# Expert tiles: GpSimd only issues gathers and scatters; row numbers on VectorE, slot entries loaded twice by the sync engine

## The chip, the cores and the metric

The kernel runs on one core of one Trainium2 chip. The metric is the device time of one execution in microseconds; the time before is the median of 3 runs. One further execution was taken with the hardware profiler, and all rows below come from that one.

## The reference, cut to what matters

16 sequences of 512 tokens, 1024 wide, go through a cross-attention block and then through a mixture of 32 experts, of which each token uses 8. The change lies in the second part:

```python
T, D, M = 16 * 512, 1024, 384
x2d = layernorm(x).reshape(T, D)
routing_weights, selected_experts = top_k(softmax(x2d @ gate_kernel), 8)
routing_weights = routing_weights / sum(routing_weights, axis=-1)
sort_idx = argsort(selected_experts.reshape(-1))
sorted_inputs = take(x2d, sort_idx // 8)                  # rows in the order of the experts
w0 = ragged_dot(sorted_inputs, gate_proj, group_sizes)    # (rows, 1024) x (1024, 384)
w1 = ragged_dot(sorted_inputs, up_proj, group_sizes)
expert_out = ragged_dot(silu(w0) * w1, down_proj, group_sizes)   # (rows, 384) x (384, 1024)
output = sum over a token's 8 experts of expert_out * routing_weights
x = x + output
```

## The kernel before, in words

A first stage does attention, the router, and writes for each expert a table of slots in device memory: a slot entry is a pair (token row, routing weight). A short stage then plans tiles of up to 512 slots of one expert each. The third stage, `experts_stage`, which the change edits, runs one loop over the tiles. A tile t needs:

- its 512 slot entries;
- its 512 token rows, gathered from device memory into `xg` by 16 indirect transfers that GpSimd (POOL) issues. A row number for each quarter of a token row is first computed from the entries (`gather_row`). There is one `xg`, so tile t+1 is gathered only after VectorE has transposed tile t out of it into `xT`;
- the gate, up and down weights of its expert, which the sync engine (SP) loads only when the expert changes (a condition on the transfer; 3 MB of gate and up in 8 transfers of 384 KB each, 1.5 MB of down in one);
- a split of rows, hidden values and weights into a high and a low part (`x_hi`/`x_lo`, `gu_hi`/`gu_lo`, `d_hi`/`d_lo`, `h_hi`/`h_lo`; high parts on ScalarE, low parts on VectorE), since each product is computed as three float32r products on TensorE;
- on TensorE 144 matmuls for gate and up (`gate_up`, L1408; 48 for each third j of the 384 hidden columns) and 72 for down (`down`, L1429);
- the eight half rows of output scaled by the routing weight, left halves by ScalarE (`left_rows`), right halves by VectorE (`right_rows`), and four scatters with addition into the output, issued by GpSimd.

Tiles come in three sizes. A full tile has 385 to 512 rows; a tile of at most 384 rows runs gate and up with 384 columns, one of at most 256 rows with 256 columns and half of the down products (`empty_group`, L1454, stands for the others). Only the last tile of an expert can be short, so a short tile is followed by a new expert.

Every engine runs its own program in its written order and waits on semaphores; nothing else sets the order. In the loop the five programs are one tile apart: while TensorE works on tile t, VectorE and ScalarE prepare tile t+1 (`tile(t+1)` of their programs) and GpSimd gathers tile t+2 and scatters tile t. VectorE's order within `tile(t)` is `down_lo` of t-1, `hidden(t-1, 0)`, transposes 0 to 3 of tile t (the first waits for all its gathers), `hidden(t-1, 1)`, transposes 4 to 7, `gate_up_lo(t, 0)` and `(t, 1)`, `hidden(t-1, 2)`, then `right_rows` between `gate_up_lo(t, 2)` and the eight `x_lo`. `hidden(t, j)` is the product of the two halves (L1342), a cast to the high part (L1345) and the low part (L1347). TensorE starts the down products of a tile with j = 0 and 1 of two groups, and needs `hidden(t, 2)` after 12 matmuls.

In GpSimd's loop before, `tile(t)` first waits for its own gathers, then `take(t-2)` waits for the scatters of tile t-3 to land and copies that tile's entries into `entry_now` (four copies, L1208), `keep(t-1)` copies the entries of tile t-1 aside (L1200), which lets SP reload `entry_in`; it waits for that load, computes `gather_row` (L1188), issues 16 gathers (L1193) and then the four scatters of tile t-2 (L1218). On SP, `load_entries(t)` waits for `keep(t-1)`, and `load_down(t-1)` stands behind it.

Of the kernel before, what the change touches and what calls it, by code (L numbers as in the profile page):

```python
# [19 lines left out]
I32 = mybir.dt.int32  # L20
# [1031 lines left out]
def experts_stage(nc, sb, sem, banks, sched_row, tiles_over, xn_dram, table, gate_proj, up_proj, down_v, out, *,  # L1052
# [21 lines left out]
    with mem:  # L1074
# [14 lines left out]
        rows_out = sb(mem, "rows_out", [P, Q, D], F32)  # L1089

        entry_in = sb(mem, "entry_in", [P, RUNS, 2], I32)
        entry_next = sb(mem, "entry_next", [P, RUNS, 2], I32)
        entry_now = sb(mem, "entry_now", [P, Q, 2], I32)
        quarter_no = sb(mem, "quarter_no", [P, 1], F32)
        gather_row = sb(mem, "gather_row", [P, RUNS], I32)
# [4 lines left out]

        gu_loaded, d_loaded, entry_loaded = sem("gu_loaded"), sem("d_loaded"), sem("entry_loaded")
        gathered, scattered = sem("gathered"), sem("scattered")
        quarter_made, rows_made, entry_taken, entry_kept = sem("quarter_made"), sem("rows_made"), sem("entry_taken"), sem("entry_kept")
        xt_ready, xt_hi, xt_lo = sem("xt_ready"), sem("xt_hi"), sem("xt_lo")
        guhi_ready, gulo_ready, dhi_ready, dlo_ready = sem("guhi_ready"), sem("gulo_ready"), sem("dhi_ready"), sem("dlo_ready")
        gu_done, silu_ready, h_ready, hhi_ready, hlo_ready = sem("gu_done"), sem("silu_ready"), sem("h_ready"), sem("hhi_ready"), sem("hlo_ready")
# [15 lines left out]
        @block.sync  # L1122
        def _(sp):
            def hold(semaphore, value):

                sp.wait_ge(semaphore, value)
                sp.sem_inc(fence["sp"], 1)

            def load_entries(t):
                first_row = sp.value_load(sched_row[0:1, bass.ds(4 * t, 1)], min_val=0, max_val=TABLE_PAD)  # L1130
                wait(sp, entry_taken, t)
                for k in range(KQ):
                    sp.dma_start(entry_in[k * QUAD:(k + 1) * QUAD, :, :].rearrange("r (q m) two -> r q (m two)", q=Q),  # L1133
                                 table[bass.ds(first_row, SLOT_ROWS), :].rearrange("(q r m) two -> r q (m two)", q=Q, r=QUAD)
                                 ).then_inc(entry_loaded, 16)

            def expert_of(t):

                e = sp.value_load(sched_row[0:1, bass.ds(4 * t + 1, 1)], min_val=0, max_val=E - 1)
                first = isinstance(t, int) and t == 0  # L1140
                only = {} if first else {"cond": sp.value_load(sched_row[0:1, bass.ds(4 * t + 2, 1)], min_val=0, max_val=1)}
                return e, only

            def load_gate_up(t):
                e, only = expert_of(t)
                wait(sp, gulo_ready, MC * t)
                for n, w in enumerate(weights_v):
                    for k in range(KQ):
                        sp.dma_start(gu_raw[k * QUAD:(k + 1) * QUAD, n, :, :],
                                     w[bass.ds(e, 1), k, :, :, :].rearrange("e r c m -> r (e c) m"), **only  # L1150
                                     ).then_inc(gu_loaded, 16)

            def load_down(t):
                e, only = expert_of(t)
                wait(sp, dlo_ready, MC * t)
                sp.dma_start(d_raw[:, :, :], down_v[bass.ds(e, 1), :, :, :].rearrange("e p c d -> p (e c) d"), **only
                             ).then_inc(d_loaded, 16)

            def tile(t):
                load_gate_up(t - 1)  # L1160
                load_entries(t)
                load_down(t - 1)
                hold(d_loaded, 16 * t)

            used = used_tiles(sp)
            load_entries(0)
            load_gate_up(0)
            load_down(0)
            load_entries(1)
            tiles_from(sp, 2, used, tile)  # L1170
            load_gate_up(used - 1)
            load_down(used - 1)
            hold(d_loaded, 16 * used)


        @block.gpsimd
        def _(pool):
            def hold(semaphore, value):

                if isinstance(value, int) and value <= 0:  # L1180
                    return
                pool.wait_ge(semaphore, value)
                pool.sem_inc(fence["pool"], 1)  # L1183

            def gather(t):

                hold(entry_loaded, 16 * KQ * (t + 1))
                pool.tensor_scalar(gather_row[:, :], entry_in[:, :, 0], float(KQ), quarter_no[:, :], ALU.mult, ALU.add  # L1188
                                   ).then_inc(rows_made, 1)
                hold(rows_made, t + 1)  # L1190
                hold(xt_ready, DC * t)
                for m in range(RUNS):
                    pool.indirect_dma_start(  # L1193
                        out=xg[:, m, :], out_offset=None, in_=quarter_rows,
                        in_offset=bass.IndirectOffsetOnAxis(ap=gather_row[:, m:m + 1], axis=0),
                        bounds_check=KQ * (T + SLOT_ROWS) - 1, oob_is_err=True).then_inc(gathered, 16)

            def keep(t):

                pool.tensor_copy(entry_next[:, :, :], entry_in[:, :, :]).then_inc(entry_taken, 1)  # L1200
                hold(entry_taken, t + 1)

            def take(t):

                hold(scattered, 16 * Q * t)
                for k in range(KQ):
                    quad = slice(k * QUAD, (k + 1) * QUAD)
                    pool.tensor_copy(entry_now[quad, :, :],  # L1208
                                     entry_next[quad, :, :].rearrange("r (q k) two -> r q k two", k=KQ)[:, :, k, :]
                                     ).then_inc(entry_kept, 1)  # L1210
                hold(entry_kept, KQ * (t + 1))

            def scatter(t):

                for q in range(Q):
                    hold(left_ready, Q * t + q + 1)
                    hold(right_ready, Q * t + q + 1)
                    pool.indirect_dma_start(  # L1218
                        out=out, out_offset=bass.IndirectOffsetOnAxis(ap=entry_now[:, q, 0:1], axis=0),
                        in_=rows_out[:, q, :], in_offset=None, bounds_check=T + SLOT_ROWS - 1, oob_is_err=True,  # L1220
                        compute_op=ALU.add).then_inc(scattered, 16)

            def tile(t):
                hold(gathered, 16 * RUNS * t)
                take(t - 2)
                keep(t - 1)
                gather(t)
                scatter(t - 2)

            used = used_tiles(pool)  # L1230
            for k in range(KQ):
                pool.memset(quarter_no[k * QUAD:(k + 1) * QUAD, :], float(k)).then_inc(quarter_made, 1)
            pool.wait_ge(quarter_made, KQ)
            gather(0)
            keep(0)
            hold(gathered, 16 * RUNS)
            gather(1)
            tile(2)
            tiles_from(pool, 3, used, tile)
            hold(gathered, 16 * RUNS * used)  # L1240
            take(used - 2)
            keep(used - 1)
            scatter(used - 2)
            take(used - 1)
            scatter(used - 1)
            hold(scattered, 16 * Q * used)


# [1 line left out]
        def _(act):  # L1250
# [23 lines left out]
            def left_rows(t, q):  # L1274
                act.wait_ge(down_done, OUT_GROUPS * t + NH * q + 1)
                if q == 0:
                    act.wait_ge(entry_kept, KQ * (t + 1))
                    wait(act, scattered, 16 * Q * t)
                act.activation(rows_out[:, q, 0:512], D_BANK[q][0][:, :], ACT.Copy,  # L1279
                               scale=entry_now[:, q, 1:2].bitcast(F32)).then_inc(left_ready, 1)  # L1280
# [31 lines left out]

        @block.vector
        def _(dve):
            def transpose_rows(t, c):
# [33 lines left out]
            def right_rows(t, q):  # L1349
                dve.wait_ge(down_done, OUT_GROUPS * t + NH * q + 2)  # L1350
                if q == 0:
                    dve.wait_ge(entry_kept, KQ * (t + 1))
# [4 lines left out]
            def tile(t):  # L1357
# [2 lines left out]
                hidden(t - 1, 0)  # L1360
                for c in range(DC // 2):
                    transpose_rows(t, c)
                hidden(t - 1, 1)
                for c in range(DC // 2, DC):
                    transpose_rows(t, c)
# [8 lines left out]
                        right_rows(t - 1, 1 + ROWS_AFTER.index(c))  # L1374

            used = used_tiles(dve)
            gate_up_lo(0, 0)
            for c in range(DC):
                transpose_rows(0, c)
                x_lo(0, c)  # L1380
            for j in range(1, MC):
                gate_up_lo(0, j)
# [112 lines left out]
```

## Time and profile before

| | |
|---|---|
| median of 3 runs | 10136.43 us (10128.39 to 10144.01) |
| the profiled execution | 10129.31 us, of which its span 10127.5 us |
| the stage of the experts (first to last gate-up matmul and what follows) | about 3247 to 10127 us of the span |
| tiles | 144 |
| busy in the span: TensorE, its weight loads, VectorE, ScalarE, GpSimd | 93%, 76%, 66%, 46%, 54% |

PE is TensorE's matmuls, PEld its weight loads, DVE VectorE, ACT ScalarE, POOL GpSimd, SPq the transfers that the sync engine issues. Times count from the start of the span. In a timeline, the first number is the start, the second the time from the first start to the last end of the merged instructions; the brackets give the engine's idle time before it and what ended it (gaps under 150 ns are not shown). Matmuls overlap: one takes 0.39 us, but the next starts 0.23 us later, so a gap shows as a larger distance between starts.

### The profile page before, as it was taken

The page shows a single profiled execution, that of the slowest core. Times are in us where ns is not written, and L with a number is a line of the kernel's source. Part 1 is how long each engine was busy: PE and PEld are TensorE (multiplying, and loading weights), DVE is VectorE, ACT ScalarE, POOL GpSimd, SP SyncE. Part 2 cuts the span into 40 slices and gives each one's busy share as a digit, 9 for nine tenths or more (in the row PEclk, how much of TensorE's full clock was granted, in tenths as well). Part 3 has the DMA queues.
Part 4 walks back from the last instruction along what each step waited for, and adds up shares of the span by engine and source line. Part 5 has one row for each costly group of instructions (what it writes and reads, how often), then busy time and mean ns, then how long its engine had stood idle before and what let it go on. Part 6 is the DMA issues. An engine that isn't in the chain of part 4 may idle for free.

```text
span 10127.5 us, 159470 instructions
## 1 busy us (share of the span) xinstructions
PE 9392.7 (93%) x44752; PEld 7659.3 (76%) x44753; DVE 6691.5 (66%) x11421; ACT 4631.5 (46%) x7714; POOL 5483.5 (54%) x5944
## 2 busy tenths in 40 slices
PE   7888888888886999999999999999999999999999
PEld 5666666666664778777788888888878878788887
DVE  7888888888885565665655565556655555655555
ACT  6776667676673333333333333333333333333333
POOL 2444344344344566666566656566566666566665
PEclk9999999999997999999999999999999999999999
DMA  1111111111111445544544554545545444544544
GB/s 74 35 39 39 35 37 37 35 41 35 35 37 53 103 107 117 111 110 107 111 103 104 123 113 110 109 103 128 109 107 112 103 110 100 124 109 107 118 107 90
DMA packets 415639, 883.44 MB, mean 87 GB/s; under 512 B 154833, under 2 KB 228561, under 8 KB 415058
## 3 DMA queue, kind: packets, MB, share of 16 engines
q0 software_dynamic: 209920, 604.72, 27.4%
q1 hardware_dynamic: 205266, 273.63, 9.6%
q8 instruction: 168, 2.75, 0.1%
q14 instruction: 285, 2.33, 0.1%
HBM read 1030.62 MB, written 375.92 MB: 139 GB/s over the span
## 4 chain that ended last, share of the span: by engine, by line
POOL 21%; issue 20%; DMA 13%; PE 11%; SPq 1%; DVE 1%; POOLq 1%; ACT 0%; DVEq 0%
POOL xg L1193 13%; DMA out_rows<-rows_out,entry_now 10%; PE bank L1408 6%; POOL out_rows L1218 5%; PE bank L1429 4%; POOL entry_now L1208 2%; DMA entry_in<-slot_table 2%; SPq L1133 1%; POOL gather_row L1188 1%; DVE xT L1319 0%; DMA xg<-xn_rows,gather_row 0%; DVE gu_lo L1330 0%; POOLq L1193 0%; POOL entry_next L1200 0%; POOLq L1183 0%
## 5 line engine op out<-in xcount | busy, mean ns | idle before, releaser
L1193 POOL DMA_INDIRECT xg<-xn_rows,gather_row x2304 | 2801.6, 1216 | 838.2 <-issue 808.0
L1408 PE MATMUL bank<-xT_hi,gu_hi 128*128 128x512 f32 (+2 forms) x6912 | 2598.3, 376 | 87.0 <-DVE xT_lo L1324 76.2
L1408 PE MATMUL bank<-xT_lo,gu_hi 128*128 128x512 f32 (+2 forms) x6912 | 2591.8, 375 | 0.0
L1408 PE MATMUL bank<-xT_hi,gu_lo 128*128 128x512 f32 (+2 forms) x6912 | 2591.7, 375 | 0.0
L1272 ACT ACTIVATE gated<-bank 128x512 f32<-128x512 f32 x432 | 258.3, 598 | 3220.5 <-PE bank L1408 3220.3
L1408 PEld LDWEIGHTS bank<-xT_hi,gu_hi 128*128 128x128 f32 x6912 | 1301.6, 188 | 333.4 <-issue 82.3
L1408 PEld LDWEIGHTS bank<-xT_hi,gu_lo 128*128 128x128 f32 x6912 | 1302.0, 188 | 227.8
L1408 PEld LDWEIGHTS bank<-xT_lo,gu_hi 128*128 128x128 f32 x6912 | 1302.2, 188 | 224.2
L1429 PE MATMUL bank<-d_hi,h_hi 128*128 128x512 f32 x3222 | 1285.0, 399 | 143.8 <-DVE h_lo L1347 143.6
L1429 PE MATMUL bank<-d_lo,h_hi 128*128 128x512 f32 x3222 | 1270.5, 394 | 0.0
L1429 PE MATMUL bank<-d_hi,h_lo 128*128 128x512 f32 x3222 | 1268.8, 394 | 0.0
L1342 DVE TENSOR_TENSOR h<-bank,gated 128x512 f32<-128x512 f32 x432 | 296.7, 687 | 1446.5 <-ACT gated L1272 1446.3
L1330 DVE TENSOR_TENSOR gu_lo<-gu_raw,gu_hi 128x2048 fp32r<-128x2048 f32 x432 | 971.1, 2274 | 184.8 <-ACT gu_hi L1261 184.8
L1319 DVE STREAM_TRANSPOSE xT<-xg 128x512 f32<-128x512 f32 x1152 | 716.9, 679 | 480.4 <-DMA xg<-xn_rows,gather_row 479.1
L1218 POOL DMA_INDIRECT out_rows<-rows_out,entry_now x576 | 906.3, 1573 | 203.6 <-issue 171.8
L400 ACT ACTIVATE probs<-bank,neg_max 128x512 f32<-128x512 f32 x1024 | 704.0, 688 | 632.1 <-DVE neg_max L530 631.0
L1208 POOL COPY entry_now<-entry_next 32x8 int32<-32x8 int32 x576 | 367.2, 638 | 1134.3 <-DMA out_rows<-rows_out,entry_now 1107.4
L1279 ACT ACTIVATE rows_out<-bank,entry_now 128x512 f32<-128x512 f32 x576 | 395.6, 687 | 1131.9 <-PE bank L1429 1053.2
L1354 DVE TENSOR_SCALAR rows_out<-bank,entry_now 128x512 f32<-128x512 f32 x576 | 430.9, 748 | 680.6 <-PE bank L1429 653.8
L1429 PEld LDWEIGHTS bank<-d_hi,h_hi 128*128 128x128 f32 x3222 | 615.1, 191 | 327.6 <-issue 204.3
L1261 ACT ACTIVATE gu_hi<-gu_raw 128x2048 fp32r<-128x2048 f32 x432 | 809.0, 1907 | 80.9 <-DMA gu_raw<-in_L_ffn_up_proj 80.9
L747 PE MATMUL bank<-ident,probs 128*128 128x128 f32 x4096 | 676.9, 291 | 167.1 <-DVE probs L541 164.6
(147 smaller groups left out, 16020.3 us busy)
## 6 DMA issues: line engine op xcount, KB each, us to landing
gu_raw<-in_L_ffn_gate_proj SPq DMA_DIRECT2D x576, 384.0 KB
gu_raw<-in_L_ffn_up_proj SPq DMA_DIRECT2D x576, 384.0 KB
d_raw<-in_L_ffn_down_proj SPq DMA_DIRECT2D x144, 1536.0 KB
xg<-xn_rows,gather_row POOLq DMA_INDIRECT x2304
x_t<-in_x SPq DMA_DIRECT2D x64, 512.0 KB
out_rows<-x SPq DMA_DIRECT2D x64, 512.0 KB, 2.6
xn_rows<-xn SPq DMA_DIRECT2D x64, 512.0 KB
entry_in<-slot_table SPq DMA_DIRECT2D x576, 4.0 KB, 1.6
```

Of the source, the lines that this page charges most:

```text
L400: act.activation(probs[h % 4][:, :], S_BANK[h % 2][:, :], ACT.Exp, bias=neg_max[:, h:h + 1], accum_out=row_sum[:, h:h + 1]).then_inc(exp_r ...
L747: last = nc.tensor.transpose(PT_BANK[h % 2][:, c * P:(c + 1) * P], probs[h % 4][:, c * P:(c + 1) * P], ident[:, :])
L1193: pool.indirect_dma_start(out=xg[:, m, :], out_offset=None, in_=quarter_rows, in_offset=bass.IndirectOffsetOnAxis(ap=gather_row[:, m:m + 1 ...
L1208: pool.tensor_copy(entry_now[quad, :, :], entry_next[quad, :, :].rearrange("r (q k) two -> r q k two", k=KQ)[:, :, k, :]).then_inc(entry_k ...
L1218: pool.indirect_dma_start(out=out, out_offset=bass.IndirectOffsetOnAxis(ap=entry_now[:, q, 0:1], axis=0), in_=rows_out[:, q, :], in_offset ...
L1261: act.activation(gu_hi[:, :, :, cols], gu_raw[:, :, :, cols].rearrange("p n c m -> p c n m"), ACT.Copy).then_inc(guhi_ready, 1)
L1279: act.activation(rows_out[:, q, 0:512], D_BANK[q][0][:, :], ACT.Copy, scale=entry_now[:, q, 1:2].bitcast(F32)).then_inc(left_ready, 1)
L1319: dve.transpose(xT[:, c, :].rearrange("p (m r) -> p m r", r=QUAD), xg[:, :, c * QUAD:(c + 1) * QUAD]).then_inc(xt_ready, 1)
L1330: dve.tensor_tensor(gu_lo[:, :, :, cols], gu_raw[:, :, :, cols].rearrange("p n c m -> p c n m"), gu_hi[:, :, :, cols].bitcast(F32), ALU.su ...
L1354: dve.tensor_scalar(rows_out[:, q, 512:1024], D_BANK[q][1][:, :], entry_now[:, q, 1:2].bitcast(F32), None, ALU.mult).then_inc(right_ready, 1)
L1408: last = nc.tensor.matmul(bank[:, 0:cols], w[:, c, n, j * P:(j + 1) * P], v[:, c, 0:cols], start=(c == 0 and w is gu_hi and v is xT_hi), s ...
L1429: last = nc.tensor.matmul(D_BANK[q][n][:, 0:cols], v[:, k, q * P:(q + 1) * P], w[:, k, n * 512:n * 512 + cols], start=(k == ks[0] == 0 and ...
```

## The change

`entry_next`, `take` and `keep` are gone, and with them all of GpSimd's arithmetic in the loop. `gather_row` is computed by VectorE, for tile t+1, right after the first transpose of tile t. SP's `load_entries(t)` waits for that (`rows_made`) instead of for GpSimd's copy. The entries that the eviction and the scatter need (`entry_now`) are loaded from the table a second time by SP, in four transfers of 32 partitions (`load_rows(t-2)`, behind `load_entries(t)` and ahead of `load_down(t-1)`), once the scatters of the tile before have landed. GpSimd's loop is 16 gathers and 4 scatters.

```diff
 SP:
+            def first_row_of(t):
+                return sp.value_load(sched_row[0:1, bass.ds(4 * t, 1)], min_val=0, max_val=TABLE_PAD)
             def load_entries(t):
-                wait(sp, entry_taken, t)
+                first_row = first_row_of(t)
+                wait(sp, rows_made, t)
...
+            def load_rows(t):
+                first_row = first_row_of(t)
+                wait(sp, scattered, 16 * Q * t)
+                for k in range(KQ):
+                    sp.dma_start(entry_now[k * QUAD:(k + 1) * QUAD, :, :],
+                                 table[bass.ds(first_row, SLOT_ROWS), :].rearrange("(q r m) two -> m r q two", q=Q, r=QUAD)[k, :, :, :]
+                                 ).then_inc(entry_kept, 16)
             def tile(t):
                 load_gate_up(t - 1)
                 load_entries(t)
+                load_rows(t - 2)
                 load_down(t - 1)
                 hold(d_loaded, 16 * t)
 GpSimd:
             def gather(t):
-                hold(entry_loaded, 16 * KQ * (t + 1))
-                pool.tensor_scalar(gather_row[:, :], entry_in[:, :, 0], float(KQ), quarter_no[:, :], ALU.mult, ALU.add
-                                   ).then_inc(rows_made, 1)
                 hold(rows_made, t + 1)
                 hold(xt_ready, DC * t)
...
-            def take(t):
-                hold(scattered, 16 * Q * t)
...
+            def scatter(t):
+                hold(entry_kept, 16 * KQ * (t + 1))
+                hold(scattered, 16 * Q * t)
                 for q in range(Q):
...
             def tile(t):
-                hold(gathered, 16 * RUNS * t)
-                take(t - 2)
-                keep(t - 1)
                 gather(t)
                 scatter(t - 2)
 VectorE:
+            def rows_to_gather(t):
+                dve.wait_ge(entry_loaded, 16 * KQ * (t + 1))
+                wait(dve, gathered, 16 * RUNS * t)
...
+                dve.tensor_scalar(gather_row[:, :], entry_in[:, :, 0], float(KQ), quarter_no[:, :], ALU.mult, ALU.add
+                                  ).then_inc(rows_made, 1)
...
                 for c in range(DC // 2):
                     transpose_rows(t, c)
+                    if c == 0:
+                        rows_to_gather(t + 1)
                 hidden(t - 1, 1)
```

On GpSimd, the loop before, from its top to the first scatter, with the semaphores that a row waits for in brackets:

```order
L1182 ISA [waits gathered]
L1208 COPY entry_now<-entry_next 32x8 [waits scattered]
L1208 COPY entry_now<-entry_next 32x8 x3
L1182 ISA
L1200 COPY entry_next<-entry_in 128x32 [waits entry_kept]
L1182 ISA [waits entry_taken]
L1188 TENSOR_SCALAR gather_row<-entry_in,quarter_no 128x16 [waits entry_loaded]
L1182 REGISTER_ALU [waits rows_made]
L1193 DMA xg<-xn_rows,gather_row 128x256 [waits xt_ready]
L1193 DMA xg<-xn_rows,gather_row 128x256 x15
```

and the same place now (L1208 is now the gather, L1220 the scatter):

```order
L1200 REGISTER_ALU [waits rows_made]
L1208 DMA xg<-xn_rows,gather_row 128x256 [waits xt_ready]
L1208 DMA xg<-xn_rows,gather_row 128x256 x15
L1200 ISA
L1200 ISA [waits entry_kept]
L1200 ISA [waits scattered]
L1220 DMA out_rows<-rows_out,entry_now 8704x1024 [waits left_ready,right_ready]
```

The waits for the scatters and for the entries have moved from ahead of the gathers to behind them. On VectorE, the loop before, around the first transposes of a tile, behind `hidden(t-1, 0)`:

```order
L1347 TENSOR_TENSOR h_lo<-h,h_hi 128x512 [waits hhi_ready]
L1317 ISA
L39 REGISTER_ALU [waits gathered]
L1319 STREAM_TRANSPOSE xT<-xg 128x512 [waits xt_lo]
L1319 STREAM_TRANSPOSE xT<-xg 128x512 x3
L1342 TENSOR_TENSOR h<-bank,gated 128x512 [waits hlo_ready,silu_ready]
```

and now:

```order
L1349 TENSOR_TENSOR h_lo<-h,h_hi 128x512 [waits hhi_ready]
L1319 ISA
L39 REGISTER_ALU [waits gathered]
L1321 STREAM_TRANSPOSE xT<-xg 128x512 [waits xt_lo]
L1310 ISA
L1314 TENSOR_SCALAR gather_row<-entry_in,quarter_no 128x16 [waits gathered,entry_loaded]
L1321 STREAM_TRANSPOSE xT<-xg 128x512 x3
L1344 TENSOR_TENSOR h<-bank,gated 128x512 [waits hlo_ready,silu_ready]
```

One instruction has come in between, which waits for a transfer of SP; three transposes and `hidden(t-1, 1)` are queued behind it. On SP, the loop before, from the last gate and up transfers to the down weights:

```order
L1149 DMA gu_raw<-in_L_ffn_up_proj 32x8x384 x4
L1130 ISA
L1130 TENSOR_LOAD sched_row
L1130 ISA x2
L1133 ISA [waits entry_taken]
L1133 DMA entry_in<-slot_table 32x4x8 x4
...
L1156 ISA [waits dlo_ready]
L1156 DMA d_raw<-in_L_ffn_down_proj 128x3x1024
```

and now:

```order
L1160 DMA gu_raw<-in_L_ffn_up_proj 32x8x384 x4
L1129 ISA
L1129 TENSOR_LOAD sched_row
L1129 ISA x2
L1135 ISA [waits rows_made]
L1135 DMA entry_in<-slot_table 32x4x8 x4
...
L1144 ISA [waits scattered]
L1144 DMA entry_now<-slot_table 32x4x2
...
L1167 ISA [waits dlo_ready]
L1167 DMA d_raw<-in_L_ffn_down_proj 128x3x1024
```

The wait in front of `entry_in` is another one, and a second wait with four transfers has come in ahead of the down weights.

## Rows read from the trace of the kernel before

**Rows 1.** The page: busy time by engine; the chain that ended last, by engine.

```profile
PE 9392.7 (93%) x44752; PEld 7659.3 (76%) x44753; DVE 6691.5 (66%) x11421; ACT 4631.5 (46%) x7714; POOL 5483.5 (54%) x5944
...
POOL 21%; issue 20%; DMA 13%; PE 11%; SPq 1%; DVE 1%; POOLq 1%; ACT 0%; DVEq 0%
```

**Rows 2.** Stretches: start:end, length, busy time (instructions) by engine, TensorE's granted clock, DMA share, GB/s.

```profile
3247.00:10112.00 6865.00, 6701.83 (x30480) 5563.79 (x30480) 4053.37 (x5036) 2439.62 (x3023) 4194.94 (x3722) 0.99 0.49 109
7523.00:7530.00 7.00, 5.33 (x13) 4.20 (x14) 3.21 (x5) 3.00 (x3) 1.21 (x6) 0.51 0.08 9
```

**Rows 3.** Groups by shape on PE in that stage, busy us, mean ns, idle before.

```profile
L1408 PE MATMUL bank<-xT_hi,gu_hi 128*128 128x512 f32 x5808 | 2268.7, 391 | 87.0 <-DVE xT_lo L1324 76.2 <-DVE rows_out L1354 9.5
...
L1408 PE MATMUL bank<-xT_hi,gu_hi 128*128 128x256 f32 x768 | 217.3, 283 | 0.0
...
L1408 PE MATMUL bank<-xT_hi,gu_hi 128*128 128x384 f32 x336 | 112.3, 334 | 0.0
```

**Rows 4.** Timeline of PE around one 256-row tile, and the last tile.

```profile
7447.98 0.39 PE L1408 MATMUL bank<-xT_hi,gu_hi 128*128 128x512 f32 x1
...
7497.16 0.28 PE L1408 MATMUL bank<-xT_hi,gu_hi 128*128 128x256 f32 x1
...
7516.11 0.47 PE L1429 MATMUL bank<-d_hi,h_hi 128*128 128x512 f32 x1 [0.82 <-DVE h_lo L1347]
...
7524.67 0.77 PE L1429 MATMUL bank<-d_hi,h_hi 128*128 128x512 f32 x1 [6.24 <-DVE h_lo L1347]
...
7533.87 0.49 PE L1408 MATMUL bank<-xT_hi,gu_hi 128*128 128x512 f32 x1 [0.63 <-DVE rows_out L1354]
...
7571.52 0.47 PE L1429 MATMUL bank<-d_hi,h_hi 128*128 128x512 f32 x1 [1.31 <-DVE h_lo L1347]
...
7585.23 0.39 PE L1408 MATMUL bank<-xT_hi,gu_hi 128*128 128x512 f32 x1
...
10085.33 0.28 PE L1408 MATMUL bank<-xT_hi,gu_hi 128*128 128x256 f32 x1
...
10111.00 0.56 PE L1454 MATMUL bank<-d_hi,h_hi 128*128 128x128 f32 x4
```

**Rows 5.** Who PE waited for, 3400 to 10127 us: total, times, longest.

```profile
PE bank L1429 <- DVE h_lo L1347: 136.6, 50, 6.3
```

**Rows 6.** Timeline of DVE, ahead of and in the same 256-row tile.

```profile
7472.37 2.48 DVE L1319 STREAM_TRANSPOSE xT<-xg 128x512 f32<-128x512 f32 x4
...
7511.71 2.49 DVE L1319 STREAM_TRANSPOSE xT<-xg 128x512 f32<-128x512 f32 x4 [5.66 <-DMA xg<-xn_rows,gather_row]
7514.12 0.65 DVE L1342 TENSOR_TENSOR h<-bank,gated 128x512 f32<-128x512 f32 x1
...
7518.29 4.45 DVE L1330 TENSOR_TENSOR gu_lo<-gu_raw,gu_hi 128x2048 fp32r<-128x2048 f32 x2
```

**Rows 7.** Timeline of ACT in the same tile.

```profile
7508.88 0.60 ACT L1272 ACTIVATE gated<-bank 128x512 f32<-128x512 f32 x1 [5.08 <-PE bank L1408]
7510.00 3.72 ACT L1261 ACTIVATE gu_hi<-gu_raw 128x2048 fp32r<-128x2048 f32 x2 [0.53 <-DMA gu_raw<-in_L_ffn_up_proj]
```

**Rows 8.** Timeline of POOL: the copies, and the first gathers of two tiles.

```profile
7474.81 4.95 POOL L1208 COPY entry_now<-entry_next 32x8 int32<-32x8 int32 x4 [7.44 <-DMA out_rows<-rows_out,entry_now]
...
7484.84 1.11 POOL L1193 DMA_INDIRECT xg<-xn_rows,gather_row  x1 [1.10 <-issue]
...
7533.06 1.10 POOL L1193 DMA_INDIRECT xg<-xn_rows,gather_row  x1 [1.10 <-issue]
```

**Rows 9.** Timeline of SP's transfers: the expert change, and the start of the stage.

```profile
7489.70 2.11 SPq L1149 DMA_DIRECT2D gu_raw<-in_L_ffn_gate_proj  x4
...
3240.18 1.75 SPq L1133 DMA_DIRECT2D entry_in<-slot_table  x4
```

**Rows 10.** The 576 transfers into entry_in, L1133, issue to landing.

```profile
DMA to landing us min/median/max: 1.5/1.6/4.4
```

**Rows 11.** Instructions on h_hi: the cast, ns min/median/max.

```profile
L1345 DVE CAST h_hi<-h x432: 426/428/754, 3270.6 to 10104.2; 128x512 fp32r<-128x512 f32 x144
```

More of the change, by code:

```diff
@@ L1091, in experts_stage @@
         entry_in = sb(mem, "entry_in", [P, RUNS, 2], I32)
-        entry_next = sb(mem, "entry_next", [P, RUNS, 2], I32)
         entry_now = sb(mem, "entry_now", [P, Q, 2], I32)
@@ L1102, in experts_stage @@
         gathered, scattered = sem("gathered"), sem("scattered")
-        quarter_made, rows_made, entry_taken, entry_kept = sem("quarter_made"), sem("rows_made"), sem("entry_taken"), sem("entry_kept")
+        quarter_made, rows_made, entry_kept = sem("quarter_made"), sem("rows_made"), sem("entry_kept")
         xt_ready, xt_hi, xt_lo = sem("xt_ready"), sem("xt_hi"), sem("xt_lo")
@@ L1127, in hold @@
                 sp.sem_inc(fence["sp"], 1)
+            def first_row_of(t):
+                return sp.value_load(sched_row[0:1, bass.ds(4 * t, 1)], min_val=0, max_val=TABLE_PAD)
             def load_entries(t):
-                first_row = sp.value_load(sched_row[0:1, bass.ds(4 * t, 1)], min_val=0, max_val=TABLE_PAD)
-                wait(sp, entry_taken, t)
+                first_row = first_row_of(t)
+                wait(sp, rows_made, t)
                 for k in range(KQ):
@@ L1169, in _ @@
             load_entries(1)
-            tiles_from(sp, 2, used, tile)
+            tile(2)
+            tiles_from(sp, 3, used, tile)
             load_gate_up(used - 1)
+            load_entries(used)
+            load_rows(used - 2)
             load_down(used - 1)
+            load_rows(used - 1)
             hold(d_loaded, 16 * used)
+            hold(entry_loaded, 16 * KQ * (used + 1))
+            hold(entry_kept, 16 * KQ * used)
         @block.gpsimd
@@ L1196, in gather @@
                         bounds_check=KQ * (T + SLOT_ROWS) - 1, oob_is_err=True).then_inc(gathered, 16)
-            def keep(t):
-                pool.tensor_copy(entry_next[:, :, :], entry_in[:, :, :]).then_inc(entry_taken, 1)
-                hold(entry_taken, t + 1)
-            def take(t):
+            def scatter(t):
+                hold(entry_kept, 16 * KQ * (t + 1))
                 hold(scattered, 16 * Q * t)
[L1206 to L1213, printed above, removed]
                 for q in range(Q):
@@ L1232, in _ @@
                 pool.memset(quarter_no[k * QUAD:(k + 1) * QUAD, :], float(k)).then_inc(quarter_made, 1)
-            pool.wait_ge(quarter_made, KQ)
             gather(0)
-            keep(0)
-            hold(gathered, 16 * RUNS)
             gather(1)
@@ L1239, in _ @@
             tiles_from(pool, 3, used, tile)
+            scatter(used - 2)
+            scatter(used - 1)
             hold(gathered, 16 * RUNS * used)
[L1241 to L1245, printed above, removed]
             hold(scattered, 16 * Q * used)
@@ L1276, in left_rows @@
                 if q == 0:
-                    act.wait_ge(entry_kept, KQ * (t + 1))
+                    act.wait_ge(entry_kept, 16 * KQ * (t + 1))
                     wait(act, scattered, 16 * Q * t)
@@ L1314, in _ @@
         def _(dve):
+            def rows_to_gather(t):
+                dve.wait_ge(entry_loaded, 16 * KQ * (t + 1))
+                wait(dve, gathered, 16 * RUNS * t)
+                if isinstance(t, int) and t == 0:
+                    dve.wait_ge(quarter_made, KQ)
+                dve.tensor_scalar(gather_row[:, :], entry_in[:, :, 0], float(KQ), quarter_no[:, :], ALU.mult, ALU.add
+                                  ).then_inc(rows_made, 1)
             def transpose_rows(t, c):
@@ L1351, in right_rows @@
                 if q == 0:
-                    dve.wait_ge(entry_kept, KQ * (t + 1))
+                    dve.wait_ge(entry_kept, 16 * KQ * (t + 1))
                     wait(dve, scattered, 16 * Q * t)
@@ L1376, in _ @@
             used = used_tiles(dve)
+            rows_to_gather(0)
             gate_up_lo(0, 0)
@@ L1379, in _ @@
                 transpose_rows(0, c)
+                if c == 0:
+                    rows_to_gather(1)
                 x_lo(0, c)
```

## The prediction

> **What bounds the kernel now.** I read the page first. TensorE is busy for 93% of the span, yet the chain that ended last runs mostly over GpSimd, its issue times and DMA [rows 1]. The two do not agree, so I went to the stage of the experts, which is all that the change edits. There the granted clock is 0.99 of full speed and TensorE is busy for 6702 of 6865 us [rows 2], but since matmuls overlap, busy time hides small gaps. Better is the time per tile. A full tile lasts 7497.16 - 7447.98 = 49.18 us, without a gap that the timeline shows [rows 4]; 5808/48 = 121 of the 144 tiles are full, 768/48 = 16 have 256 rows and 336/48 = 7 have 384 [rows 3]. In full tiles TensorE is the bound, and GpSimd, busy for 4195 of 6865 us [rows 2], goes round its loop in step with it: the chain follows GpSimd only because it has hardly more slack than TensorE, not because TensorE waits for it.
>
> The 256-row tile is another matter. The one shown lasts 7533.87 - 7497.16 = 36.71 us, the last tile of all, which has nothing behind it to prepare, about 10111.0 + 0.56 - 10085.33 = 26.2 us [rows 4]. So 10.5 us are lost in each of 15, about 158 us, and the full tile behind the one shown takes 7585.23 - 7533.87 = 51.36, 2.2 us too long. That is all there is to win.
>
> What is waited for in it? TensorE waits 0.82 us and then 6.24 us for the low part of h [rows 4]; such waits make up 136.6 us of the stage past its first tiles [rows 5]. VectorE makes h, in a fixed order. It sat idle for 5.66 us in front of the first transpose, until the gathers of the next tile landed at 7511.71; behind these transposes stood `hidden(t, 1)` at 7514.12, then transposes, 4.45 us of `gate_up_lo`, and `hidden(t, 2)`, with no pause, and TensorE could go on at 7524.67 [rows 4, 6]. The gathers landed late because GpSimd had begun them at 7484.84 [rows 8], although the transposes that free `xg` had ended at 7472.37 + 2.48 = 7474.85 [rows 6]. In between it waited for its scatters, copied for 4.95 us [rows 8] and waited for SP's entries. These 10 us are what the change takes out.
>
> **The change part by part.** Call the shown 256-row tile H and the tiles behind it B and C.
>
> *GpSimd's copies, waits and arithmetic go.* It issues B's gathers as soon as `xg` is free: 7474.85 plus the 1.10 us that it needs to get going [rows 8], 7475.95, some 8.9 us sooner. If they then take as long as before, they land at 7511.71 - 8.9 = 7502.8, and VectorE, free at 7511.71 - 5.66 = 7506.05 [rows 6], no longer waits for them.
>
> *VectorE's new instruction is cheap, its wait is not.* One 128x16 operation per tile costs less than the 0.6 us that one 128x512 transpose takes (2.49/4) [rows 6]; nothing on the path below a microsecond decides. But it waits for the entries of C. SP issues these right behind the gate and up weights of B, 3 MB from 7489.70 on [rows 9], which land at about 7510.00, when ScalarE's wait for them ended [rows 7]. Before, the entries were issued long after the weights and took 1.6 us; the slowest of all, 4.4 us [rows 10], belongs to the four issued at 3240.18 [rows 9], behind the first down weights. So I take it that entries land behind weights that are ahead of them in SP's queue. The Trainium skill says the same in "DMA: Bandwidth & Descriptors", section "Queues, rings and completion order": each DMA engine takes the descriptors of one ring in order; by that rule VectorE is held until the weights are in, and without it the sum would be that of the first rival below.
>
> The entries then land between at once and 1.6 us after 7510.0; with three transposes (1.9 us) behind, `hidden(H, 1)` starts between 7511.9 and 7513.5, with some allowance for the instruction itself 7513.1 as my value, against 7514.12. All that follows on VectorE is back to back, so TensorE resumes 1.0 us sooner (bounds 0.6 and 2.2). The wait of 6.24 us, and with it the granted clock of 0.51 in the 7 us behind it [rows 2], the lower of the two levels, 1.2 GHz, stay. 15 tiles by 1.0 us: **15 us** (9 to 33).
>
> *The tile behind.* C's gathers can start when the last transposes of B end. They ended where `gate_up_lo` began, at 7518.29 [rows 6], so now at 7517.3, and with 1.10 us to get going the gathers begin at 7518.4 instead of 7533.06 [rows 8], 14.7 us sooner. That removes waits such as the 1.31 us in B [rows 4]. All waits for the low part of h are 136.6 us in 50 [rows 5]; 15 tiles like H have 15 x (6.24 + 0.82) = 106 of them, so 30.6 us lie in the remaining 20, in tiles behind short ones or in 384-row tiles. I take all of it: **31 us** (20 if a third of them has another cause, 40 if they cost clock as well).
>
> *Full tiles.* Nothing: TensorE leaves no gap there. GpSimd's 20 issues are hidden under its 49 us; if they were not, each microsecond would cost 121 us over the stage.
>
> *SP's second load.* `load_rows` waits for the scatters of the tile before, which end sooner too, and then takes about 1.75 us to issue four transfers [rows 9] and 1.6 to land [rows 10]. The eviction needs the entries only when the first down group is done, after 7524. H's predecessor's scatters are issued right behind gathers that end about 9 us sooner than now, so I count nothing. Without this cover each microsecond late costs TensorE up to one per short tile, 15 us. The down weights, queued behind this wait, are needed a whole tile later: nothing.
>
> *Start and end of the stage.* The first gathers wait for the same transposes, the last scatters follow the last eviction: nothing.
>
> The sum is 15 + 31 = 46 us off the profiled execution's 10129.3, which gives 10083. That execution lies 7 us below the median of the runs, 10136.4; on the median's scale it is 10090, which I predict. If this branch holds I expect 10070 to 10110.
>
> **The rivals.**
> *Entries are not held up, or the weights land sooner* (gathers drawn forward leave them room). Then `hidden(H, 1)` starts when ScalarE's part is ready, 7508.88 + 0.60 = 7509.48 [rows 7], 4.6 us sooner than 7514.12. 15 x 4.6 + 31 = 100 us: 10036, and less by up to 15 x 7 x 0.49 = 51 us if TensorE's shorter wait no longer costs it the clock [rows 2]. For it: GpSimd's gathers leave the stretch of the weights earlier. Against: the slow entries at the start.
>
> *Full tiles pay.* GpSimd would now issue gathers while VectorE computes `hidden(t, 2)`, for which TensorE is just in time in every full tile; today it is idle there (its copies have ended, the gathers not begun, [rows 8]). The cast in it takes 428 ns as a rule but up to 754 [rows 11]. If every full tile's cast meets a gather at the wrong moment, 0.1 to 0.3 us x 121 tiles, say 24 us, is given back: 10114. The Trainium skill, "SBUF — State Buffer", section "Who interferes with whom", says that a VectorE cast in a two-port mode and a GpSimd instruction block each other wholly, by order of issue, and so speaks against moving GpSimd's work there. A full collision of all 121 casts cannot exceed 0.33 x 121 = 39 us by rows 11, which stays within the gain.
>
> *Slower.* In H's stretch the scatters of the tile before now follow the gathers at once and share the DMA engines with B's weights. Each microsecond that the weights land later moves `hidden(H, 1)` by one and costs 15 us; the gain of 46 is gone at 3 us, and 0.2% is lost at 4.4 us, that is if 20.3 us of load become 24.7: 10157. For it: the order of transfers changes just there. Against: gathers fill the same stretch today.
>
> *The change does not do what it says.* VectorE's row numbers or SP's entries come so late that gathers begin when they do now: no difference, 10136.
>
> **How the numbers follow.** First branch 0.50, first rival 0.15, full tiles pay 0.17, slower 0.08, no effect 0.10. A change of under 0.2% (20 us) is about what a measurement of this kernel can't tell from none. The first branch is faster nearly throughout, the first rival wholly, half of the second; that gives faster 0.70, same 0.19, slower 0.11. The range leaves out the far end of the first rival, and the slower rival: 10035 to 10130.
>
> **What would show it.** GpSimd's first gather begins about 1 us behind the fourth transpose of the second group, in every tile, and its idle time lies there. VectorE no longer waits for gathers in a 256-row tile, but in the new instruction, until just after ScalarE's wait for the weights ends. The 6.2 us wait of TensorE stays in 15 tiles, the 0.8 us wait goes, and the waits of under 5 us behind them go. Full tiles stay at 49.18 us; if they take 49.3 or more, and the median cast of h is above 428 ns, the second rival holds. The prediction is wrong if 256-row tiles fall to 32 us or less, or rise above 37.

## The result and the profile after

The changed kernel takes 10277.04 us (median of 6 runs, 10275.75 to 10281.17) against 10131.82 us for the kernel before in the same measurement: a ratio of 1.0143, 95% interval 1.0130 to 1.0156. It is slower by 145 us; the prediction was 10090, and faster. The profiled execution below took 10280.85 us, its span 10279.1.

First the page (busy time by engine, and the chain that ended last), which answers to [rows 1]:

```profile
PE 9431.4 (92%) x44752; PEld 7683.1 (75%) x44753; DVE 6708.4 (65%) x11566; ACT 4629.9 (45%) x7714; POOL 5208.0 (51%) x5080
...
PE 56%; DMA 5%; DVE 4%; SPq 2%; issue 1%; ACT 0%; POOL 0%; DVEq 0%; ACTq 0%; POOLq 0%
PE bank L1415 38%; PE bank L1436 19%; DMA entry_in<-slot_table 5%; DVE gu_lo L1332 1%; DVE xT L1321 1%; SPq L1160 1%; SPq L1135 1%; DVE xT_lo L1326 0%; ACT gu_hi L1254 0%; DVE h L1344 0%; POOL xg L1208 0%; DVE h_hi L1347 0%; DVE h_lo L1349 0%; SPq L1129 0%; DVE rows_out L1356 0%
```

GpSimd has left the chain (21% before, 0% now), as the edit intends. TensorE has taken its place, and behind it stands the transfer of the entries, 5% instead of 2% before. The waits say who stands behind it (total us, times, longest; 3400 to 10270 us; the first row answers to [rows 5]):

```profile
PE bank L1436 <- DVE h_lo L1349: 245.0, 44, 8.7
...
DVE gather_row L1314 <- DMA entry_in<-slot_table: 329.0, 31, 12.5
...
ACT gu_hi L1254 <- DMA gu_raw<-in_L_ffn_up_proj: 44.1, 15, 4.0
```

VectorE waits 329 us for the entries, TensorE 245 us instead of 136.6 for VectorE, and ScalarE 44.1 us for weights, once in each of 15 tiles (18.7 before). By kind of tile, mean time from the first gate-up matmul to that of the next tile, worked out from the starts in the two traces (the last tile, 26.2 us in both, left out):

| | before | after | sum of the difference |
|---|---|---|---|
| 15 tiles of 256 rows | 36.8 | 44.3 | +112 |
| 7 tiles of 384 rows | 38.0 | 47.1 | +63 |
| 121 full tiles, the ones behind a short tile among them | 49.75 | 49.53 | -27 |

That makes +148 of the 152 us between the two spans. Now the same 256-row tile as in [rows 4 to 9]: it starts at 7608.80 instead of 7497.16, so 111.64 us are to be taken off for a comparison. The timeline, of PE, DVE, ACT, POOL and SP in turn:

```profile
7608.80 0.28 PE L1415 MATMUL bank<-xT_hi,gu_hi 128*128 128x256 f32 x1
...
7635.53 0.77 PE L1436 MATMUL bank<-d_hi,h_hi 128*128 128x512 f32 x1 [8.60 <-DVE h_lo L1349]
...
7644.26 0.76 PE L1436 MATMUL bank<-d_hi,h_hi 128*128 128x512 f32 x1 [5.01 <-DVE h_lo L1349]
...
7653.15 0.49 PE L1415 MATMUL bank<-xT_hi,gu_hi 128*128 128x512 f32 x1 [0.63 <-DVE rows_out L1356]
...
7703.23 0.39 PE L1415 MATMUL bank<-xT_hi,gu_hi 128*128 128x512 f32 x1
...
7618.54 0.71 DVE L1321 STREAM_TRANSPOSE xT<-xg 128x512 f32<-128x512 f32 x1 [1.01 <-DMA xg<-xn_rows,gather_row]
7631.59 0.23 DVE L1314 TENSOR_SCALAR gather_row<-entry_in,quarter_no 128x16 int32<-128x16 int32 x1 [12.33 <-DMA entry_in<-slot_table]
7631.73 1.89 DVE L1321 STREAM_TRANSPOSE xT<-xg 128x512 f32<-128x512 f32 x3
7633.55 0.65 DVE L1344 TENSOR_TENSOR h<-bank,gated 128x512 f32<-128x512 f32 x1
...
7624.59 3.71 ACT L1254 ACTIVATE gu_hi<-gu_raw 128x2048 fp32r<-128x2048 f32 x2 [3.48 <-DMA gu_raw<-in_L_ffn_up_proj]
...
7587.45 2.18 POOL L1208 DMA_INDIRECT xg<-xn_rows,gather_row  x1 [16.32 <-DVE xT L1321]
...
7612.14 2.58 POOL L1220 DMA_INDIRECT out_rows<-rows_out,entry_now  x1 [0.31 <-issue]
...
7601.40 2.11 SPq L1160 DMA_DIRECT2D gu_raw<-in_L_ffn_gate_proj  x4
...
7606.37 5.68 SPq L1135 DMA_DIRECT2D entry_in<-slot_table  x4
```

Read it from POOL: the gathers begin 21.35 us ahead of the tile instead of 12.32, and the four scatters follow them at 7612.14. The weights are in at 7624.59, 15.8 us into the tile (12.8 before). The entries, issued right behind them, are in only at 7631.6, 7.0 us later; VectorE has stood for 12.33 us with one of eight transposes done, and `hidden(H, 1)` runs at 7633.55, 24.75 us into the tile instead of 16.96. TensorE pays that in full: its two waits in the tile are 8.60 and 5.01 us instead of 0.82 and 6.24, and the tile lasts 44.35 us instead of 36.71. The stretches that answer to [rows 2], the stage and the time behind the first wait:

```profile
3247.00:10260.00 7013.00, 6737.48 (x30467) 5586.26 (x30468) 4070.43 (x5180) 2437.45 (x3021) 3918.98 (x2860) 0.98 0.48 107
7635.00:7649.00 14.00, 8.46 (x21) 6.43 (x22) 10.21 (x12) 2.93 (x3) 8.43 (x7) 0.63 0.45 159
```

The granted clock is low around these waits, as it was before: 0.63 over 14 us in which TensorE resumes from two waits, 0.51 over 7 us with one. Over the whole stage it is 0.98, before 0.99.

What do the DMA engines do meanwhile? The queues (q0 GpSimd's, q1 SP's; packets, MB, share of the 16 engines) in the stretches 7617 to 7620, 7620 to 7623 and 7624 to 7630:

```profile
q1 hardware_dynamic: 405, 0.59, 96.4%
q0 software_dynamic: 35, 0.08, 11.7%
...
q0 software_dynamic: 125, 0.51, 85.7%
q1 hardware_dynamic: 118, 0.18, 22.3%
...
q0 software_dynamic: 337, 1.25, 104.7%
q1 hardware_dynamic: 337, 0.01, 7.9%
```

At first the weights have the engines almost to themselves. From 7620 on, when the scatters' packets arrive, the two queues move nearly the same number of packets, 125 and 118, then 337 and 337, whatever their size. A row of the scatter is 4 KB, a piece of the weights 1.5 KB, a piece of the entries 32 bytes: so 0.01 MB of entries takes as long as the 1.25 MB of scatters beside it.

### The profile page after: what moved, and what is told of

The parts are those of the page before. It is cut to its first block, busy times and chain, and to the rows that moved or that the text cites. A ratio compares the mean times of both kernels' runs of the same rounds, so it can differ in the third digit from the quotient of the medians.

```text
span 10279.1 us, 160918 instructions
## 1 busy us (share of the span) xinstructions
PE 9431.4 (92%) x44752; PEld 7683.1 (75%) x44753; DVE 6708.4 (65%) x11566; ACT 4629.9 (45%) x7714; POOL 5208.0 (51%) x5080
## 4 chain that ended last, share of the span: by engine, by line
PE 56%; DMA 5%; DVE 4%; SPq 2%; issue 1%; ACT 0%; POOL 0%; DVEq 0%; ACTq 0%; POOLq 0%
PE bank L1415 38%; PE bank L1436 19%; DMA entry_in<-slot_table 5%; DVE gu_lo L1332 1%; DVE xT L1321 1%; SPq L1160 1%; SPq L1135 1%; DVE xT_lo L1326 0%; ACT gu_hi L1254 0%; DVE h L1344 0%; POOL xg L1208 0%; DVE h_hi L1347 0%; DVE h_lo L1349 0%; SPq L1129 0%; DVE rows_out L1356 0%
## 5 line engine op out<-in xcount | busy, mean ns | idle before, releaser
L1208 POOL DMA_INDIRECT xg<-xn_rows,gather_row x2304 | 2925.8, 1270 | 2880.1 <-DVE xT L1321 2216.1
L1220 POOL DMA_INDIRECT out_rows<-rows_out,entry_now x576 | 1015.7, 1763 | 231.6 <-issue 173.0
L747 PEld LDWEIGHTS bank<-ident,probs 128*128 128x128 f32 x4096 | 513.0, 148 | 420.1 <-DVE probs L541 308.5
L530 DVE TENSOR_REDUCE neg_max<-bank 128x1 f32<-128x512 f32 x1024 | 699.6, 683 | 113.2 <-PE bank L736 85.2
```

Source lines behind the costliest of these rows:

```text
L530: dve.tensor_reduce(neg_max[:, h:h + 1], S_BANK[h % 2][:, :], AX.X, ALU.max, negate=True).then_inc(max_ready, 1)
L747: last = nc.tensor.transpose(PT_BANK[h % 2][:, c * P:(c + 1) * P], probs[h % 4][:, c * P:(c + 1) * P], ident[:, :])
L1208: pool.indirect_dma_start(out=xg[:, m, :], out_offset=None, in_=quarter_rows, in_offset=bass.IndirectOffsetOnAxis(ap=gather_row[:, m:m + 1 ...
L1220: pool.indirect_dma_start(out=out, out_offset=bass.IndirectOffsetOnAxis(ap=entry_now[:, q, 0:1], axis=0), in_=rows_out[:, q, :], in_offset ...
```

## The experiments

**1. Entries ahead of the weights.**

```diff
             def tile(t):
-                load_gate_up(t - 1)
                 load_entries(t)
+                load_gate_up(t - 1)
                 load_rows(t - 2)
```

> The changed kernel with one line of SP's loop moved: the four transfers of the next entries stand ahead of the gate and up weights instead of behind them. Theory (the entries are late, because they come behind the weights and then take turns with the scatters on the DMA engines, and VectorE's wait of 12.3 us for them holds hidden(H, 1) and all behind it): VectorE no longer waits for entries (329 us in 31 waits before, now under 20 us). What is left in a 256-row tile is the wait for the weights: gu_hi still starts 15.8 us into the tile, gate_up_lo 1.9 us later, 4.5 us long, then hidden(H, 2), so TensorE resumes about 23.5 us into the tile instead of 34, and the tile takes 33 us instead of 44.3, a 384-row tile 38 instead of 47.2; full tiles stay at 49.2. 10277 - 15 x 11.3 - 7 x 9 = 10045; down to 9990 if the shorter wait of TensorE no longer costs it the clock. Rival (what costs is that the weights land later beside the scatters and that TensorE falls to the lower clock; VectorE's wait lies beside that): the wait for entries goes, the tile stays above 42 us, 10240 or more.

Measured: 10043.12 us, ratio to before 0.9903 (0.9887 to 0.9920). 256-row tiles take 32.4 us, 384-row tiles 38.0. VectorE's wait for the entries is gone from the list; TensorE's is 51.6 us in 22. VectorE's timeline in the same tile (start 7447.2):

```profile
7457.53 0.19 DVE L1314 TENSOR_SCALAR gather_row<-entry_in,quarter_no 128x16 int32<-128x16 int32 x1
7457.63 1.89 DVE L1321 STREAM_TRANSPOSE xT<-xg 128x512 f32<-128x512 f32 x3
7459.52 0.69 DVE L1344 TENSOR_TENSOR h<-bank,gated 128x512 f32<-128x512 f32 x1
...
7463.72 4.45 DVE L1332 TENSOR_TENSOR gu_lo<-gu_raw,gu_hi 128x2048 fp32r<-128x2048 f32 x2
7468.09 0.68 DVE L1344 TENSOR_TENSOR h<-bank,gated 128x512 f32<-128x512 f32 x1
```

One line of order turns a loss of 145 us into a gain of 100, since the entries now have neither weights nor scatters beside them: ahead of this tile SP issues them at 7421.58 and the weights only at 7439.79, and from 7421.58 until the entries are in, GpSimd's queue moves nothing. The theory holds, the rival falls.

**2. Row numbers on GpSimd again.** The instruction and its wait for the entries go back to GpSimd, ahead of the gathers; the rest stays as changed.

```diff
 GpSimd, gather(t):
+                hold(entry_loaded, 16 * KQ * (t + 1))
+                hold(gathered, 16 * RUNS * t)
+                pool.tensor_scalar(gather_row[:, :], entry_in[:, :, 0], ...).then_inc(rows_made, 1)
 VectorE, tile(t):
-                    if c == 0:
-                        rows_to_gather(t + 1)
```

(and the start of the loops to match.)

> The changed kernel with the row numbers computed by GpSimd again, right ahead of its gathers; SP's order and the second load of entries stay as changed. The entries land as late as in the changed kernel (about 7 us after the weights), but now GpSimd waits for them, and nothing that TensorE needs within the tile is queued behind. Theory (the place of the wait costs, not the lateness as such): the 256-row tile takes about 33 us, the 384-row tile 38, gathers begin about 6 us sooner than in the changed kernel behind such a tile, the tile behind takes 50 to 51 us: 10045 to 10065. Rival (weights and clock): unchanged within 30 us, 10250 to 10280. Second rival (the arithmetic on GpSimd costs, as its copies did before): the waits of TensorE in the tile behind come back, 30 us of them, 10075.

Measured: 10040.96 us, ratio 0.9900 (0.9883 to 0.9916); 256-row tiles 32.1 us, 384-row tiles 37.9. GpSimd's waits and timeline show that the entries are as late as ever (tile start 7446.8, so 23 us into it):

```profile
POOL gather_row L1207 <- DMA entry_in<-slot_table: 345.9, 31, 11.8
```

```profile
7469.77 0.49 POOL L1207 TENSOR_SCALAR gather_row<-entry_in,quarter_no 128x16 int32<-128x16 int32 x1 [11.05 <-DMA entry_in<-slot_table]
```

GpSimd waits 346 us, as VectorE did, yet TensorE waits for VectorE as little as in run 1 (49.8 us in 22). Only gathers are queued behind this wait. In this tile they begin at 7471.37, and VectorE transposes their rows at 7498.17, well into the tile behind, after a wait of 4.79 us; it still has to wait for ScalarE after that (1.53 us), so the full tile does not suffer. So not the lateness costs, but what is queued behind it.

**3. Row numbers later on VectorE.**

```diff
                 hidden(t - 1, 2)
+                rows_to_gather(t + 1)
                 right_rows(t - 1, 0)
```

(and out of the transposes.)

> The changed kernel with VectorE's row numbers moved from behind the first transpose to behind hidden(t-1, 2), the last thing that TensorE needs of VectorE in a tile. The entries should land at about the same time as hidden(H, 2) ends (some 24 us into the tile), so that the wait shrinks to a microsecond or two and holds only right_rows and the third gate_up_lo. Theory: the 256-row tile takes 33 to 34 us, 384-row tiles 38, full tiles 49.2 (gathers begin some 6 us later in each, which still leaves them time): 10045 to 10070. Rival (weights and clock): 10240 or more. Rival (gathers that begin late bring the waits for gathers back): tiles behind short ones take 51.4 instead of 50, 10075 or more.

Measured: 10121.21 us, ratio 0.9976 (0.9967 to 0.9986): the theory's number missed by 50 us. The wait for entries is gone, but the 256-row tile takes 37.6 us. The timeline of a tile that starts at 4044.24, POOL and DVE:

```profile
4031.63 1.09 POOL L1208 DMA_INDIRECT xg<-xn_rows,gather_row  x1 [17.41 <-issue]
...
4059.99 2.49 DVE L1321 STREAM_TRANSPOSE xT<-xg 128x512 f32<-128x512 f32 x4 [6.96 <-DMA xg<-xn_rows,gather_row]
```

In the full tile before, the row numbers now wait for `hidden(t-1, 2)`; the gathers begin 12.6 us ahead of the short tile, as in the kernel before, run into the weights, and VectorE waits 6.96 us for them (5.66 in [rows 6]). This is the last rival of the expectation, in the short tile itself rather than in the one behind. Against runs 1 and 2 it tells what early gathers are worth: some 80 us.

**4. Half of the entries.**

```diff
-                for k in range(KQ):
+                for k in range(KQ if isinstance(t, int) and t < 2 else KQ // 2):
                     sp.dma_start(entry_in[k * QUAD:(k + 1) * QUAD, :, :]...
```

(and the counts in the waits for entries to match.)

> The changed kernel, in which from the third tile on only two of the four transfers of the next entries are issued (256 packets of 32 bytes instead of 512); the other half of the rows keeps the entries of an earlier tile, so that half of the gathered rows are not those of the reference. All else is as changed, the scatters too. Theory (small packets of the entries and packets of 4 KB of the scatters take turns, about 50 of each per us): the entries land 3.8 us after the weights instead of 7.5, VectorE's wait falls from about 12 to 8.5 us, the 256-row tile takes about 40.5 us instead of 44.3. Rival (the entries wait for the scatters of the tile before to end, or for their end on the write path): the landing does not change, 44.3 us. Second rival (the time is that of getting through behind the weights, a constant): no change either, but the entries then land together and at once.

Measured: 10234.09 us in one run; 256-row tiles 42.4 us. The timeline (DVE, ACT; the same tile, start 7572.7):

```profile
7592.73 0.23 DVE L1314 TENSOR_SCALAR gather_row<-entry_in,quarter_no 128x16 int32<-128x16 int32 x1 [9.58 <-DMA entry_in<-slot_table]
...
7587.65 3.71 ACT L1254 ACTIVATE gu_hi<-gu_raw 128x2048 fp32r<-128x2048 f32 x2 [2.68 <-DMA gu_raw<-in_L_ffn_up_proj]
```

The entries come 5.1 us after the weights instead of 7.0. The queues in the stretch 7587.5 to 7591.5:

```profile
q0 software_dynamic: 220, 0.84, 104.8%
q1 hardware_dynamic: 212, 0.01, 7.6%
```

Again they move in equal numbers. Fewer packets take less time, so the second rival falls; the first falls too, since scatters go on when the entries are in (from 7592 to 7594 GpSimd's queue moves 105 packets, SP's 4). The 3.8 us expected was half of 7.5, and that halving was wrong: at 212 packets in 4 us, 256 pieces need about 4.8 us (an estimate from these rows), near the 5.1 measured, and 512 would need nearly 10. In the changed kernel they needed only 7.0 because the scatters ran out first (from 7630 to 7631.6 SP's queue moves 200 packets, GpSimd's 46). The mean tile is 42.4 us and not 40.5 also because in several tiles the weights themselves came about 2 us later than in the changed kernel, for a reason that no run here shows.

**5. No scatters.**

```diff
                 for q in range(Q):
                     hold(left_ready, Q * t + q + 1)
                     hold(right_ready, Q * t + q + 1)
-                    pool.indirect_dma_start(out=out, ... compute_op=ALU.add).then_inc(scattered, 16)
+                    pool.sem_inc(scattered, 16)
```

> The changed kernel without its four scatters per tile (the experts' rows are computed and scaled, but not added to the output; the waits stay where they were). Orders and entries as changed. Theory (the entries are late because the scatters of the tile before take the DMA engines in turn with them, and the weights are some 1.7 us late for the same reason): entries land at most 1.6 us behind the weights, weights at 12.6 us into the tile or sooner; VectorE's wait for entries in a 256-row tile falls from 12 us to 2 to 5, the tile from 44.3 to between 33 and 36.5 us, the 384-row tile from 47 to about 38: 10050 to 10090. Rival (512 packets of 32 bytes take some 7 us after 3 MB of weights in any company): wait and tile as changed, 42 us or more, 10230 or more.

Measured: 10076.64 us in one run; 256-row tiles 35.5 us, 384-row tiles 38.0. The timeline (ACT, DVE; tile start 7473.2):

```profile
7486.61 3.72 ACT L1251 ACTIVATE gu_hi<-gu_raw 128x2048 fp32r<-128x2048 f32 x2 [1.07 <-DMA gu_raw<-in_L_ffn_up_proj]
...
7487.33 0.23 DVE L1311 TENSOR_SCALAR gather_row<-entry_in,quarter_no 128x16 int32<-128x16 int32 x1 [3.33 <-DMA entry_in<-slot_table]
7487.47 1.89 DVE L1318 STREAM_TRANSPOSE xT<-xg 128x512 f32<-128x512 f32 x3
7489.28 0.65 DVE L1341 TENSOR_TENSOR h<-bank,gated 128x512 f32<-128x512 f32 x1
```

Without scatters the entries are in 0.7 us behind the weights instead of 7.0, and the weights 13.4 us into the tile instead of 15.8 (12.8 before). The scatters are the cause of nearly all of the first delay, and of 2.4 of the 3.0 us of the second.

**6. Scatters held back until the weights are in**, on top of run 1.

```diff
                 gather(t)
+                hold(gu_loaded, 16 * 2 * KQ * (t + 1))
                 scatter(t - 2)
```

> Entries ahead of the weights as in the first experiment, and GpSimd's scatters of tile t-2 besides held back until the gate and up weights of tile t are in, so that the weights share the DMA engines with gathers alone (where the expert does not change the wait is over at once). Theory (scatters slow the weights): weights land at 10 to 12 us into the tile instead of 14 to 15, and the 3.2 us wait of TensorE in 15 tiles goes: 256-row tiles 28 to 30 us instead of 32.2, 10000 to 10025. Against it: the scatters land as much later, and the eviction of the short tile, which waits for them, comes late; if that counts, TensorE waits as long for the eviction (in the tile behind) as it saves: 10040 to 10060. Rival (the weights take 20 us in any company): they land as before and the scatters come late for nothing, 10050 to 10080.

Measured: 10187.55 us, ratio 1.0044 (1.0031 to 1.0058). That is slower than any of the numbers expected. The timeline (ACT, DVE, PE; tile start 7534.5):

```profile
7547.67 3.71 ACT L1255 ACTIVATE gu_hi<-gu_raw 128x2048 fp32r<-128x2048 f32 x2 [0.83 <-DMA gu_raw<-in_L_ffn_up_proj]
...
7567.34 0.75 DVE L1357 TENSOR_SCALAR rows_out<-bank,entry_now 128x512 f32<-128x512 f32 x1 [9.86 <-DMA entry_now<-slot_table]
...
7557.63 0.47 PE L1437 MATMUL bank<-d_hi,h_hi 128*128 128x512 f32 x1 [2.92 <-DVE h_lo L1350]
...
7568.07 0.44 PE L1462 MATMUL bank<-d_hi,h_hi 128*128 128x128 f32 x2 [2.97 <-ACT rows_out L1273]
...
7573.64 0.79 PE L1416 MATMUL bank<-xT_hi,gu_hi 128*128 128x512 f32 x1 [5.13 <-DVE rows_out L1357]
```

The weights do come sooner, at 13.1 us instead of 14.5 in run 1, but TensorE's wait is the same 2.92 us that run 1 has in this tile: VectorE works there without a pause from its transposes through `gate_up_lo` to `hidden(H, 2)`, so weights at 14.5 us are not late. (They can be: in two tiles of run 1 they came 16.2 us into the tile, and these tiles took 33.8 and 34.0 us.) And the scatters, landing late, hold up `load_rows`, which waits for them: `entry_now` keeps VectorE 9.86 us from the eviction, and TensorE waits 2.97 and 5.13 us for it. Such waits of TensorE for the eviction add up to 138 us (82.5 for VectorE's half, 55.5 for ScalarE's), against 19.3 in run 1, most of the 144 us between the two. The expectation had named this cost, but as no larger than what sooner weights would save. Runs 1 and 2 remain the best, at 0.990 of before.

## Why the prediction was wrong, by its steps

- *The gathers begin 8.9 us sooner.* They begin 9.0 us sooner. They did not land as much sooner (VectorE's transposes start 9.7 us into the tile, 14.55 before; the prediction had them landed at 5.6), yet VectorE's wait for them shrank from 5.66 to 1.01 us.
- *VectorE's instruction costs under 0.6 us, its wait is for entries behind the weights.* 0.19 us as a rule; and the entries do come behind the weights.
- **The step that failed: "The entries then land between at once and 1.6 us after 7510.0"**, that is, after the weights, which were themselves taken to land when they did. In the changed kernel they landed 7.0 us after weights that were 3 us later in this tile (1.7 us by ScalarE's waits, (44.1 - 18.7)/15). The 1.6 us was read from transfers that ran in other company [rows 10]: before, SP's load waited for GpSimd's copy and that for the scatters to land, so no scatter ran beside the entries. The term that was to give 15 us thus cost 112 in the 256-row tiles. Run 5 takes the company away, and the step comes out as it was predicted: `hidden(H, 1)` 16.1 us into the tile (7513.1 - 7497.16 = 15.9 predicted), tiles of 35.5 us (35.7), 10077 in all. The Trainium skill, "DMA: Bandwidth & Descriptors", section "Queues, rings and completion order", has both halves: the prediction used the order within one ring, and the same section says that each engine goes round between the queues that have work, a packet at a time. From 7620 us on the trace agrees that the queues share by number, 337 to 337, not by bytes; how many rows one turn holds, no run here shows.
- *Each microsecond of delay of `hidden(H, 1)` costs the tile one.* 7.8 us later, 7.64 us longer. The price was right.
- *The 384-row tiles* had no term but the waits to be saved, and no reason was given for leaving the new wait out there; this is the second step that failed. They too precede a new expert, and the same wait made each 9 us longer: 63 us, over a third of the loss.
- *The tile behind, 31 us.* The full tiles together are 27 us shorter, within its 20 to 40; the one shown takes 50.08 instead of 51.36. The 384-row tiles, in which it also looked for these waits, have no such gain: with the entries' wait gone they take 38.0 us in run 1, as before.
- *Full tiles pay* did not occur: their median stayed at 49.19 us, the cast of h at a median of 428 ns, and at most 656 instead of 754.
- *SP's second load, nothing.* In the changed kernel it lies behind the entries' wait, and TensorE waits 9.5 us for the eviction, as before. Once the entries' wait is gone the cover is thin: 19.3 us in run 1, and much more in run 6.
- *Slower*, at a chance of 0.08, had the right place: scatters that follow the gathers at once and share the engines with B's weights. It priced the wrong transfer. The weights lost 3.0 us in this tile and 1.7 in the mean, below its own limit of 4.4; the small transfer behind them lost the rest. Had the entries been put in its sum, 7.8 us x 15 would have given 117 us, against the 112 measured.
- *Entries are not held up, 10036* is what runs 1 and 2 reach by two ways, 10043 and 10041; in the tile shown `hidden(H, 1)` starts 12.3 us into it, as that rival has it (7509.48 - 7497.16). The changed kernel itself did not meet its condition.

## What to carry to other kernels

When a wait moves to another engine, price it by what is queued behind it there: the same late transfer cost some 240 us on VectorE and nothing on GpSimd. Take a small transfer's time only from a stretch in which the same other queues are busy, and if it is needed soon, issue it ahead of the bulk load, not behind. And when an edit draws traffic forward, list every transfer in the stretch it moves into, the small ones first.

## What was not expected of the hardware

In the stretch of the late entries, a queue's share of the DMA engines went by its packets, not by its bytes: in 6 us 337 small packets passed beside 337 of mostly 4 KB. And 512 pieces of 32 bytes took 7 us in the company of scatters, 0.7 us without.

Equal numbers were not the rule throughout. From 7602 to 7611, right behind the issue of the weights, GpSimd's queue moved only 96 packets (0.26 MB, two gathers' worth) beside SP's 1061, although GpSimd issued seven gathers in that time. Why, no run here shows, nor whether it is the reason that the gathers took 31.1 us from their first issue to VectorE's transposes instead of 26.9.
